# Ternary weights made in smaller pieces over attention and the first MLP sample, output bias added in attention, and the low part of the turned source on GpSimd

**Profile.** The page is one execution under the profiler, slowest core; times in us unless marked ns, Lnnn a source line. Parts: engine busy times, 40 slices in busy tenths (PEclk is TensorE's granted clock), DMA queues, the critical chain, the costliest instruction groups (busy, mean ns, idle before and its releaser), DMA issues.

```text
span 892.4 us, 15380 instructions
## 1 busy us (share of the span) xinstructions
PE 863.7 (97%) x5030; PEld 755.2 (85%) x5030; DVE 745.1 (83%) x1761; ACT 527.7 (59%) x933; POOL 282.6 (32%) x280
## 2 busy tenths in 40 slices
PE   6999999999989999999999999999999999999997
PEld 4898989898878888978789897887978889787896
DVE  6889989899997588887988879788887878879776
ACT  4667656575556647474565746657474574845634
POOL 1033212111131426334152442525334162342421
PEclk9999999999999999999999999999999999999999
DMA  9143343443411122314222241322314223151201
GB/s 329 38 139 129 124 153 119 142 143 114 156 61 57 63 69 73 119 48 164 71 94 94 71 144 68 117 94 71 118 52 160 75 90 118 47 165 66 76 25 48
DMA packets 45684, 91.46 MB, mean 102 GB/s; under 512 B 4944, under 2 KB 29392, under 8 KB 45648
## 3 DMA queue, kind: packets, MB, share of 16 engines
q1 hardware_dynamic: 45232, 90.20, 29.7%
q10 hardware_dynamic: 416, 0.80, 0.3%
HBM read 52.71 MB, written 38.27 MB: 102 GB/s over the span
## 4 chain that ended last, share of the span: by engine, by line
PE 87%; DVE 6%; issue 3%; ACT 2%; DMA 1%; POOL 0%; DVEq 0%; POOLq 0%; ACTq 0%
PE pH L1222 30%; PE pO L1364 13%; PE pH L1383 13%; PE pO L1403 13%; PE pO L1369 7%; PE pO L1261 3%; PE pO L1222 3%; PE pT L1212 2%; PE pT L1286 2%; PE pH L1286 1%; DVE x2T_l L1049 1%; DMA qkv_raw<-qkv_w_dram 1%; DVE hT_l L1014 1%; ACT pH L652 1%; ACT hT_h L657 1%
## 5 line engine op out<-in xcount | busy, mean ns | idle before, releaser
L298 POOL TENSOR_TENSOR rstd<-veps,half 128x4 f32<-128x4 f32 x62 | 75.1, 1212 | 356.7 <-DVE veps L291 354.9
L1364 PE MATMUL pO<-w_hl,hT_h 128*128 128x512 f32 x512 | 131.2, 393 | 0.0
L1014 DVE TENSOR_TENSOR hT_l<-pH,hT_h 128x512 fp32r<-128x512 f32 x128 | 85.5, 687 | 48.2 <-ACT hT_h L657 48.1
L652 ACT ACTIVATE pH<-pH,b1c 128x512 f32<-128x512 f32 x128 | 84.7, 662 | 53.0 <-PE pH L1222 46.1
L702 ACT ACTIVATE u_sb<-pH,cols 128x512 f32<-128x512 f32 x128 | 87.7, 690 | 38.3 <-PE pH L1383 37.1
L1364 PEld LDWEIGHTS pO<-w_hl,hT_h 128*128 128x128 f32 x512 | 92.1, 189 | 16.6
L1136 DVE TENSOR_TENSOR uT_l<-u_sb,uT_h 128x512 fp32r<-128x512 f32 x128 | 88.7, 693 | 5.8 <-ACT uT_h L706 1.3
L1383 PE MATMUL pH<-x2T_h,fq 128*128 128x512 f32 x256 | 80.9, 399 | 10.8 <-DVE hT_l L1014 10.8
L669 ACT ACTIVATE x1T_h<-x 128x512 fp32r<-128x512 f32 x28 | 16.1, 624 | 108.5 <-DMA x<-x_blocks 108.5
L1383 PE MATMUL pH<-x2T_l,fq 128*128 128x512 f32 x256 | 80.0, 395 | 0.0
L657 ACT ACTIVATE hT_h<-pH 128x512 fp32r<-128x512 f32 x128 | 77.0, 601 | 4.0
(11 more groups left out here) (167 smaller groups left out, 1890.0 us busy)
## 6 DMA issues: line engine op xcount, KB each, us to landing
x_blocks<-blocks SPq DMA_DIRECT2D x28, 512.0 KB, 2.7
src_sb<-src_dram SPq DMA_DIRECT2D x16, 512.0 KB, 4.1
x_dram<-x_sb SPq DMA_DIRECT2D x16, 512.0 KB, 2.9
x_in<-x_dram SPq DMA_DIRECT2D x16, 512.0 KB, 3.7
r_sb<-src_dram SPq DMA_DIRECT2D x16, 512.0 KB, 3.3
out_dram<-o_sb SPq DMA_DIRECT2D x15, 512.0 KB, 3.4
x<-x_blocks SPq DMA_DIRECT2D x56, 128.0 KB, 2.9
x_turned<-x_blocks SPq DMA_DIRECT2D x56, 128.0 KB, 2.9
```

The lines of the kernel that those rows point to most:

```text
L298: nc.gpsimd.tensor_tensor(rstd[n][:], veps[n][:], half4[:], ALU.pow).then_inc(scale_done[n], 1)
L652: nc.scalar.activation(pH[:, m % 4], pH[:, m % 4], ACT.Gelu, bias=b1c[:, m:m + 1]).then_inc(g_done, 1)
L1014: nc.vector.tensor_tensor(hT[1][:, m], pH[:, m % 4], hT[0][:, m].bitcast(F32), ALU.subtract).then_inc(hl_done, 1)
L1364: return nc.tensor.matmul(pO[:, t % 2], hT[0][:, m, t * P:(t + 1) * P], w2_hl[:, m], start=m == 0, stop=m == M - 1)
```

**Starting point.**

| | before |
|---|---|
| time, median of 3 runs | 891.11 us (890.59 to 893.16) |
| profiled execution: time, span | 894.22 us, 892.4 us |
| TensorE (PE) busy | 863.7 us, 97% |
| VectorE (DVE) busy | 745.1 us, 83% |
| ScalarE (ACT) busy | 527.7 us, 59% |
| GpSimd (POOL) busy | 282.6 us, 32% |
| share of the chain that ended last: PE, DVE, issue | 87%, 6%, 3% |
| attention stage, MLP stage | about 0 to 266 us, 266 to 892 us |
| granted TensorE clock | full speed in every slice |

**Computes.**

```python
# LN: layer norm without gain; LN_g: with gain and bias; feature map elu(x) + 1
xn = LN_g(src, g1, be1)
q, k, v = split(xn @ qkv_w + qkv_b)              # 16 heads of 16
kf, qf = elu(k) + 1, elu(q) + 1
y = (qf @ (kf^T v)) / max(qf @ sum(kf), 1e-6)    # per head
x = src + y @ out_w + out_b
h = gelu(LN_g(x, g2, be2) @ w1 + b1)             # 256 -> 1024
x = LN(src + (x + h @ w2 + b2))
def quantize(W):                                 # ternary: -1, 0 or 1
    return clip(round(W / (mean(abs(W)) + 1e-5)), -1, 1)
u = relu(x @ quantize(W1).T + fb1)               # 256 -> 1024
out = LN(x + u @ quantize(W2).T + fb2)
```

**Patch.**

- The bias out_b is added by GpSimd to x_sb in the attention stage, before x is stored, and no longer to x_in in the MLP stage. The store of sample i moves to the next step but one of the queue, and the layer norm of x_in and the residual now wait for the load itself.
- The low part xT_l of the turned source, for samples 3 to 14, is made by GpSimd, behind its layer-norm scale of the sample after and ahead of the bias; that of sample 15 stays on VectorE. The DMA that refills src_turned now waits for the low part as well.
- The threshold of W1 is made in step 5 and that of W2 in step 11. fq1 is made in eight pieces of 256 elements per partition, one in each of the attention steps 6 to 10 and 12 to 14; fq2 in four pieces of 512, in the first steps of the MLP stage. TensorE waits for fq2 ahead of the first second-MLP product. Scratch buffers shrink, and ek, k1 and kf lie elsewhere in memory.

```diff
@@ -109,9 +109,13 @@
             w2_raw = sb(ph, "w2_raw", [P, M, D])
             w_scaled = sb(ph, "w_scaled", [P, C * F])
-            below = sb(ph, "below", [P, C * F])
+            below1 = sb(ph, "below1", [P, C * F // 4])
             f1_raw = sb(ph, "f1_raw", [P, C, F])
+            ek = sb(ph, "ek", [P, T, D])
+            k1 = sb(ph, "k1", [P, T, D])
+            kf = sb(ph, "kf", [P, T, D])
             f2_raw = sb(ph, "f2_raw", [P, M, D])
+            below2 = sb(ph, "below2", [P, C * F // 4])
             rows_kv = sb(ph, "rows_kv", [P, 2 * D])
             row_v = sb(ph, "row_v", [P, D])
             be1_wide = sb(ph, "be1_wide", [P, C, P])
...
@@ -327,16 +329,20 @@
                     else:
                         sp.wait_ge(x_done, 2 * (i + 3 - RING))
                     sp.dma_start(src_sb[:, slot], rows_of(src_rows, i + 2)).then_inc(s_src[slot], 16)
+                if i >= 2:
+                    store_x(i - 2)
                 if turns:
                     sp.wait_ge(blocks0_done, i + 2 - DIRECT)
                     sp.dma_start(xhat_blocks, src_blocks).then_inc(s_blocks0, 16)
                     sp.wait_ge(s_blocks0, 16 * (i + 2 - DIRECT))
+                    sp.wait_ge(xl_done, 2 * (i + 1))
                     for j in range(P // Q):
                         sp.dma_start(*turned_quadrant(src_turned, xhat_blocks, j)).then_inc(s_turned0, 16)
-                if exists(i, 1):
-                    sp.wait_ge(x_done, 2 * i)
-                    sp.dma_start(rows_of(x_dram, i - 1), x_sb[:]).then_inc(s_stored, 16)
+            def store_x(i):
+
+                sp.wait_ge(xb_done, i + 1)
+                sp.dma_start(rows_of(x_dram, i), x_sb[:]).then_inc(s_stored, 16)
             attention_step(0)
             sp.dma_start(f1_raw[:], fw1.rearrange("(c p) n -> p c n", p=P)).then_inc(s_f1, 16)
...
@@ -414,11 +421,11 @@
             pool.memset(eps4[:], LN_EPS).then_inc(setup_act, 1)
             pool.wait_ge(setup_act, 6)
-            def add_bias(j):
-
-
-                pool.wait_ge(s_x, 16 * (j + 1))
-                nc.gpsimd.tensor_tensor(x_in[:], x_in[:],
+            def add_bias(i):
+
+
+                pool.wait_ge(x_done, 2 * (i + 1))
+                nc.gpsimd.tensor_tensor(x_sb[:], x_sb[:],
                                         row_out[:].rearrange("p (o d) -> p o d", o=1).broadcast_to([P, T, D]),
                                         ALU.add).then_inc(xb_done, 1)
@@ -444,10 +451,23 @@
                 pool.wait_ge(pool_levels, 4 * (j - 4) + 4)
                 nc.gpsimd.tensor_tensor(veps[LN_SRC][:], var[:], eps4[:], ALU.add).then_inc(moments_done[LN_SRC], 1)
+            def low_src(j):
+
+                for c in range(C):
+                    pool.wait_ge(xh_done, 2 * j + c + 1)
+                    nc.gpsimd.tensor_tensor(in_order(xT[1][:, c]), by_token(src_turned, c),
+                                            in_order(xT[0][:, c].bitcast(F32)), ALU.subtract).then_inc(xl_done, 1)
+
             def attention_step(i):
                 if i >= DIRECT - 1:
                     src_moments(i + 2)
                 scale(pool, LN_SRC, i + 2)
+                if i >= DIRECT - 1:
+                    low_src(i + 1)
+                if i >= 1:
+                    if i == 1:
+                        pool.wait_ge(s_rows_out, 16)
+                    add_bias(i - 1)
             scale(pool, LN_SRC, 0)
             scale(pool, LN_SRC, 1)
@@ -457,16 +477,15 @@
                     low_part(w_scaled[:], [w[:].rearrange("p a b -> p (a b)") for w in w1s], 0)
                 if i == 3:
                     low_part(w2_raw[:], [w2_hl[:, :, 0:D], w2_hl[:, :, D:2 * D]], 1)
-            pool.wait_ge(s_rows_out, 16)
-            add_bias(0)
             scale(pool, LN_X, 0)
+            add_bias(S - 3)
             def mlp_step(i, back, front, ahead):
                 if front:
                     pool.wait_ge(s_res, 16 * (i + 2))
-                    pool.wait_ge(xb_done, i + 2)
+                    pool.wait_ge(s_x, 16 * (i + 2))
                     nc.gpsimd.tensor_tensor(r_sb[:], r_sb[:], x_in[:], ALU.add).then_inc(r_done, 1)
                     pool.wait_ge(r_done, 2 * (i + 1) + 1)
                     pool.wait_ge(x1_done, T * (i + 2))
@@ -477,9 +496,12 @@
                     scale(pool, LN_Z, i - 1)
                 if back and front:
                     add_ffn_bias(i)
+                elif not back:
+                    add_bias(S - 2)
                 if ahead:
-                    add_bias(i + 2)
                     scale(pool, LN_X, i + 2)
+                if not back:
+                    add_bias(S - 1)
                 if ahead:
                     scale(pool, LN_R, i + 1)
...
@@ -870,7 +892,7 @@
                     stats(LN_SRC, j, src_sb[:, slot], (2,))
                 elif ahead:
                     if n == LN_X:
-                        dve.wait_ge(xb_done, 1)
+                        dve.wait_ge(s_x, 16)
                         stats(LN_X, 0, x_in)
                     else:
                         src_stats(j, slot)
@@ -891,9 +913,9 @@
                 if ahead:
                     if not by_pool:
                         moments_level(3, dve, n, j)
-                    if exists(i, DIRECT - 1):
+                    if i == S - 2:
                         low_src(i + 1)
-                    else:
+                    elif not exists(i, DIRECT - 1):
                         split(i + 1, xh_done, xl_done, xT)
                 else:
                     split(0, x1h_done, x1l_done, x1T)
@@ -903,17 +925,18 @@
                 divide(i, 0)
                 denominators(i, 1)
-            def ternary(k):
-
-
-                n, quarter = k // 4, k % 4
-                raw, q = ((f1_raw, fq1), (f2_raw, fq2))[n]
-                part = slice(quarter * C * F // 4, (quarter + 1) * C * F // 4)
-                raw, q = (x[:].rearrange("p a b -> p (a b)")[:, part] for x in (raw, q))
-                nc.vector.tensor_scalar(below[:, part], raw, thr_neg[:, n:n + 1], None,
+            def ternary(n, k, parts):
+
+
+                size = C * F // parts
+                raw, q, below = ((f1_raw, fq1, below1), (f2_raw, fq2, below2))[n]
+                raw, q = (x[:].rearrange("p a b -> p (a b)")[:, k * size:(k + 1) * size] for x in (raw, q))
+                if n or k:
+                    dve.wait_ge(tern_done, F1_PARTS * n + k)
+                nc.vector.tensor_scalar(below[:, 0:size], raw, thr_neg[:, n:n + 1], None,
                                         ALU.is_lt).then_inc(below_done, 1)
-                dve.wait_ge(below_done, k + 1)
-                nc.vector.scalar_tensor_tensor(out=q, in0=raw, scalar=thr[:, n:n + 1], in1=below[:, part],
+                dve.wait_ge(below_done, F1_PARTS * n + k + 1)
+                nc.vector.scalar_tensor_tensor(out=q, in0=raw, scalar=thr[:, n:n + 1], in1=below[:, 0:size],
                                                op0=ALU.is_gt, op1=ALU.subtract).then_inc(tern_done, 1)
             def scale_w1(c):
...
-                dve.wait_ge(thr_done, 3)
-                nc.vector.tensor_scalar(thr[:], thr[:], 0.5, None, ALU.mult).then_inc(thr_done, 1)
-                dve.wait_ge(thr_done, 4)
+                dve.wait_ge(thr_done, 4 * n + 2)
+                nc.vector.tensor_scalar(thr_neg[:, n:n + 1], thr[:, n:n + 1], -0.5, None,
+                                        ALU.mult).then_inc(thr_done, 1)
+                dve.wait_ge(thr_done, 4 * n + 3)
+                nc.vector.tensor_scalar(thr[:, n:n + 1], thr[:, n:n + 1], 0.5, None, ALU.mult).then_inc(thr_done, 1)
+                dve.wait_ge(thr_done, 4 * n + 4)
             dve.memset(ones[:], 1.0).then_inc(setup_dve, 1)
@@ -1002,11 +1026,15 @@
             attention_step(0, more_biases, v_bias)
             attention_step(1, lambda: scale_w1(0), lambda: scale_w1(1), shift_b1)
-            for i in range(2, LAST):
+            for i in range(2, FIRST):
                 attention_step(i)
-            attention_step(LAST, None, abs_total, thresholds)
-            for n in range(4):
-                attention_step(LAST + 1 + n, lambda: ternary(2 * n), lambda: ternary(2 * n + 1))
+            attention_step(FIRST, None, lambda: abs_total(0), lambda: thresholds(0, FIRST))
+            for i in range(FIRST + 1, LAST):
+                attention_step(i, None, lambda: ternary(0, i - FIRST - 1, F1_PARTS))
+            attention_step(LAST, None, lambda: abs_total(1), lambda: thresholds(1, LAST))
+            for i in range(LAST + 1, S - 1):
+                attention_step(i, None, lambda: ternary(0, i - FIRST - 2, F1_PARTS))
+            attention_step(S - 1)
...
@@ -1069,6 +1097,8 @@
                         dve.wait_ge(r2_done, T * j + 2)
                         stats(LN_R, j, r2, (0, 1))
                         if not exists(j, 1):
+                            ternary(1, 1, F2_PARTS)
+                            ternary(1, 2, F2_PARTS)
```

(55 more changed lines are left out.)

**Predicted.** TensorE, busy for 97% of the span, was taken to bound the kernel, so only its idle stretches could be won back. The terms 10.8 + 3 - 5 - 2 gave about 7 us won, so 884 us, range 874 to 893.

**Outcome.** Faster: a run takes 1.1% less time than it did.

| | before | after |
|---|---|---|
| time, median of 4 runs | 892.13 us (890.59 to 893.16) | 882.06 us (881.90 to 882.21) |
| profiled execution: time, span | 894.22, 892.4 us | 881.90, 880.1 us |
| VectorE busy | 745.1 us | 720.5 us |
| GpSimd busy | 282.6 us | 304.7 us |
| TensorE busy, 340 to 840 us of the span | 489.2 us | 500.0 us |

The ratio of after to before is 0.9889, 95% interval 0.987 to 0.9907: the change makes the kernel faster by about 1.1%. The granted TensorE clock is full speed in both.

A forecast was written before the change was run, and what follows sets the result against it.

The forecast's parts named there:

- Main cause: MLP loop: GpSimd's bias addition holds up the second x2T_l subtraction, hT_l comes late, and TensorE stands 1.35 us.
- The gain of the loop: MLP loop: taking the bias addition out wins back the whole TensorE wait, 10.8 us in 8 samples.
- The low part on GpSimd: Attention: TensorE waits for xT_l, made in two halves of 1.15 us; 0.4 us in each of 12 steps, 5 us lost.
- The long weight subtractions: Attention: pushed back by the added bias, they hold up kf; 2 us lost.
- The thinner ternary pieces: Last attention steps and switch to the MLP: less TensorE waiting for kf and in smaller waits; 3 us won.
- The sum: Whole kernel: 10.8 + 3 - 5 - 2, about 7 us won, so 884 us.
- The strongest way to slower: Attention: GpSimd halves of about 2 us make TensorE wait some 2 us in 12 steps, about 900 us; slower 0.13.

**Why the prediction was right, and which terms were off.**

The forecast was 884 us (874 to 893), faster, by about 7 us; measured were 882.06 us, 10.1 us less than before by the medians and 12.3 us less by the two profiled executions.

**Main cause: right.** The step was that GpSimd's addition of the output bias to x_in stops one VectorE subtraction in the MLP loop (x2T_l, the low part of the second MLP's input), that TensorE waits for the four subtractions hT_l behind it, and that taking the addition out of the loop wins this back. The longest subtraction of x2T_l fell from 2.89 to 0.69 us, all 13 loop steps take about 37.08 us where 38.67 us lay between two late ones, and the loop is 12.7 us shorter. Leaving the addition in the old kernel's loop but beginning it behind the subtractions took the span from 892.4 to 879.6 us; an addition nobody reads, put back into the new kernel's loop, took it from 880.1 to 894.6 us. So it is the overlap in time, not the work and not the wait of the layer norm for the bias. Moving the bias alone gave 883.18 us, with the loop as short as in the new kernel.

What is stopped can be told in part by its operands. x2T_l reads two operands from SBUF, and the second of the pair did not end before GpSimd was through. The subtractions of hT_l, with one operand in PSUM, keep their 0.69 us beside a GpSimd addition of the same size (timeline of the run with the bias begun later):

```profile
416.66 2.40 POOL L493 TENSOR_TENSOR x2b<-x,row_fb 128x1024 f32<-128x1024 f32 x1
...
416.99 0.69 DVE L1016 TENSOR_TENSOR hT_l<-pH,hT_h 128x512 fp32r<-128x512 f32 x1 [0.60 <-ACT hT_h L659]
...
418.35 0.69 DVE L1016 TENSOR_TENSOR hT_l<-pH,hT_h 128x512 fp32r<-128x512 f32 x1 [0.67 <-ACT hT_h L659]
```

The Trainium skill, page "SBUF — State Buffer", section "Who interferes with whom", has this rule: "A DVE instruction with two SBUF inputs contends with a GpSimd instruction that reads SBUF". The traces agree, with 2.89 us against 0.69 us for x2T_l, and 2.77 us against 0.67 us for kf, which reads ek and k1 from SBUF. The Trainium skill, page "SBUF — State Buffer", section "SBUF: two separate sides", has it that the one that starts first keeps the shared pair of SBUF ports for its whole instruction. The trace agrees here too: the first x2T_l, begun ahead of the bias, ran in full, the bias took 2.64 us where 2.40 us is its time when free, and only the second x2T_l waited to its end.

Two whole tensors from SBUF are not needed for it, though. In attention of the old kernel `below`, the comparison that begins a ternary piece, reads one tensor and one number per partition from SBUF, and took 2.30 us beside the first bias addition; with the bias moved alone the same row took 0.48 us. TensorE of the old kernel then waited 1.81 us for kf.

**The gain of the loop: mis-sized, 10.8 us for 12.7 us.** The forecast took TensorE's recorded idle time, 1.35 us in each of 8 steps. A late product costs 38.67 - 37.08 = 1.59 us: 0.24 us more lies in the product that follows the wait, 7.70 us against 7.46 us, which counts as busy. Lengths of steps give the right sum, idle rows do not.

**The low part on GpSimd: right in kind, mis-sized, 5 us for about 3 us.** The forecast was 0.4 us of waiting in each of 12 steps. A half took 1.26 to 1.30 us, not the estimated 1.15 us, and TensorE did wait for it, but the six steps from 107 to 203 us grew by 1.7 us in all, about 0.28 us each. With the low part back on VectorE the span was 3.2 us shorter than that of the change, so it is a loss, though not of 5 us. 2.0 us of it had come up by 107 us, in part because it pushes the weight subtractions further back, which the forecast did not have.

**The long weight subtractions: right in kind, 2 us forecast, about 1.2 us measured.** The forecast was that the bias alone pushes them back, into kf. With the low part back on VectorE the steps around them grew by 1.2 us, and with the bias moved alone by 1.1 us. In the new kernel they begin at 66.50 us, behind the low part too, take 4.60 us, the kf beside the first takes 2.77 us, and those steps grow by 3.4 us; what exceeds 1.2 us belongs to the low part.

**The thinner ternary pieces: right in sign, 3 us forecast, 5.0 us measured** by the lag of the chain from 203 to 266 us, and 4.1 us by the spans of the runs with and without them where bias and low part are the same. The forecast took the 2.5 us that TensorE waits for kf as the price of the ternary work alone; 1.8 us of it stood behind the `below` that the bias addition held up. Moving the bias alone freed that row, but won next to nothing there: another ternary row, fq, was then held for 2.77 us in place of 0.75 us by a GpSimd addition to r_sb.

**The sum is nearer than its terms, by luck.** Attention was forecast as a loss of 4 us and came out at a loss of 0.2 us, and the loop won 1.9 us more than forecast: every term was too pessimistic, and between the profiled executions 12.3 us were won, not 7 us. The time still fell only 2 us below the forecast, because the forecast counts down from the old kernel's median of 891.11 us, while the execution from which its rows come took 894.22 us.

The strongest way to slower was GpSimd halves of 2 us each, with TensorE waiting some 2 us in 12 steps. It did not come: the halves of 1.28 us end just behind the time at which TensorE wants them.

**What to carry to other kernels.**

Where VectorE and GpSimd share a stage, look for a VectorE row whose longest time is several times its median, and see what GpSimd runs in that stretch: most rows held up here have two operands in SBUF (x2T_l, kf, fq), one has a single tensor there (`below`). Move the GpSimd instruction in time before moving work to another engine. One wait that let GpSimd begin about 1.2 us later, against the subtraction, won as much as moving the whole addition to another stage (span 879.6 against 881.0 us). The new kernel still has such rows: kf at 68.88 and 86.07 us, and at 307.50 us, on the chain that ended last, an fq of 2.76 us where one of that size takes 0.75 us when free. And price a stall by the distance between equal products of two steps, not by the idle rows.

**What the runs showed of the hardware that was not expected.**

- The old kernel's time varies more than that of the kernels without the overlap, and the landing of x_in may be why. Only 8 of 13 steps came late in its trace; where x_in landed late enough that VectorE had begun the second x2T_l first, the bias waited instead (2.90 us at 347.50 us). At 1.59 us each, no late step gives a span of 879.7 us and 13 give 900.4 us (estimate from these rows). Its 13 later runs lie between 891.32 and 901.61 us, those of the new kernel with an addition nobody reads between 893.17 and 901.60 us, and the kernels without the overlap each stay within 2.3 us. The other runs left no trace, so that the number of collisions makes their spread is likely, not shown.
- Small GpSimd instructions wait as well: nmr, 4 numbers per partition, took 0.58 us beside VectorE's xT_l in the old kernel (at 139.81 us), and 0.20 us at the same place of the new one (144.20 us), where that subtraction no longer ran on VectorE.
